# Router of a mixture-of-experts layer on the residual rows with centred weights, one step of the tile loop sooner

### What does this kernel compute?

```python
# x (1250, 1024) float32; 21250 weighted edges make a sparse 1024 x 1024 matrix W
W = zeros((1024, 1024)).at[src, dst].add(edge_weight)
x = x + layernorm(x) @ W.T + bias                      # "x1" in the kernel
h = layernorm(x)                                       # "xln2"
logits = h @ router_w.T                                # 8 experts
top, which = top_k(logits, 2)
gate = softmax(top)
y_e = gelu(h @ w1[e].T + b1[e]) @ w2[e].T + b2[e]      # experts, hidden size 512
x = x + sum over the two experts of gate * y_e
```

### What was edited?

The router now multiplies the residual rows `x1` instead of the normalised rows. Its weights are centred once (each expert's mean over the 1024 columns is subtracted), so a row's mean drops out, and the row's scale is positive and the same for all experts: the order of the logits stays, and the scale is applied inside the exponential of the gates (`gate_exp`). Turn, split, router, route, rank and scatter of a tile stand one step earlier, and the loop has TILES + 1 steps. The gates become a function of their own, behind `rank_slots` but in the last step. The sums for the centring are eight small matmuls in step 0, five small VectorE operations in step 1. Step 1 and 2 have orders of their own on TensorE and VectorE: VectorE does route, rank_slots and gates of tiles 0 and 1 both in step 2.

```diff
@@ def tiles(body)
-            for t in range(TILES + 2):
+            for t in range(TILES + 1):
                 body(t, t % 2)
@@ gpsimd: scales, gnn_tile
                 if c >= 4:
                     pool.wait_ge(S["xln2_done"], c - 3)
+                    pool.wait_ge(S["exp_done"], c - 3)
...
-                if t >= 2:
-                    scatter(t - 2, h)
+                if t >= 1:
+                    scatter(t - 1, 1 - h)
@@ scalar: gnn_tile
                 if t >= 2:
-                    high2(t - 2)
+                    high2(t - 1)
                 if 2 <= t < TILES:
                     high_unit(t - 2)
                 if 1 <= t < TILES - 1:
                     high1(t + 1, 1 - h)
-                if t >= 2:
-                    act.wait_ge(S["nb_done"], t - 1)
-                    if t >= 3:
-                        act.wait_ge(S["gate_done"], t - 2)
-                    act.activation(ex[:], m8[:, 1:2], ACT.Exp, bias=nb[:], scale=1.0 / SCALE).then_inc(S["exp_done"], 1)
-                if t < TILES + 1:
-                    act.wait_ge(S["stats_done"], t + 2)
-                if 1 <= t < TILES + 1:
+                if t == 1:
+                    high2(0)
+                act.wait_ge(S["stats_done"], t + 2)
+                if t == TILES:
+                    gate_exp(t - 1, ab[:, h, 0, 1:2])
+                if t >= 1:
                     norm2(t - 1, 1 - h, ab[:, h, :, 1])
                 if t < TILES - 2:
                     norm1(t + 2, h, ab[:, h, :, 0])
+                if 1 <= t < TILES:
+                    gate_exp(t - 1, ab[:, h, 0, 1:2])
+
+            def gate_exp(t, scale):
+                act.wait_ge(S["nb_done"], t + 1)
+                if t >= 1:
+                    act.wait_ge(S["gate_done"], t)
+                act.activation(ex[:], nb[:], ACT.Exp, scale=scale).then_inc(S["exp_done"], 1)
@@ vector
+            def centre_router():
+                dve.wait_ge(S["rw_summed"], 1)
+                T_(dve.tensor_scalar(rmean[:, 0, :], psR[:, 0:E], 1.0 / D, None, ALU.mult))
+                T_(dve.scalar_tensor_tensor(rmean[:, 1, :], psR[:, E:2 * E], 1.0 / D, rmean[:, 0, :], ALU.mult, ALU.add))
+                T_(dve.scalar_tensor_tensor(rw[:], rw[:], SCALE, rmean[:, 1, :].unsqueeze(1).to_broadcast([P, KB, E]),
+                                            ALU.mult, ALU.subtract))
+                T_(dve.tensor_copy(rws[:, :, 0:E], rw[:]))
+                dve.tensor_tensor(rws[:, :, E:2 * E], rw[:], rws[:, :, 0:E], ALU.subtract).then_inc(S["rws_done"], 1)
@@ route: its last part becomes gates(t, h)
-                dve.tensor_scalar(nb[:], m8[:, 0:1], -1.0 / SCALE, None, ALU.mult).then_inc(S["nb_done"], 1)
+                dve.tensor_scalar(nb[:], m8[:, 1:2], m8[:, 0:1], 1.0 / SCALE, ALU.subtract, ALU.mult).then_inc(S["nb_done"], 1)
...
+
+            def gates(t, h):
+
+                K = c_rt.link
                 dve.wait_ge(S["exp_done"], t + 1)
@@ residual
                     dve.wait_ge(S["xln2_done"], t - 1)
+                    dve.wait_ge(S["t2_done"], t - 1)
@@ vector: gnn_tile
-                if 1 <= t < TILES + 1:
+                if t >= 1:
                     residual(t - 1, 1 - h)
+                if t == 1:
+                    low1(2, 0)
+                if t == 2:
+                    route(0, 0)
+                if t >= 1:
                     dve.wait_ge(S["x1_done"], t)
                     bn(x1[:, 1 - h, :], 1)
                     aggr(t + 1, 1, 1, True)
-                if t >= 2:
-                    low2(t - 2)
+                if t == 1:
+                    centre_router()
+                if t >= 1:
+                    low2(t - 1)
                 if 2 <= t < TILES:
                     low_unit(t - 2)
+                if t == 2:
+                    rank_slots(0, 0)
+                    gates(0, 0)
                 if t >= 2:
-                    route(t - 2, h)
-                if 1 <= t < TILES - 1:
+                    route(t - 1, 1 - h)
+                if 2 <= t < TILES - 1:
                     low1(t + 1, 1 - h)
-                if t >= 2:
-                    rank_slots(t - 2, h)
+                if t == TILES:
+                    gates(t - 1, 1 - h)
+                    rank_slots(t - 1, 1 - h)
+                elif t >= 2:
+                    rank_slots(t - 1, 1 - h)
+                    gates(t - 1, 1 - h)
                 if t < TILES:
                     start_stats(t + 2)
@@ tensor: turn2, gnn_tile
             def turn2(t, h):
-                pe.wait_ge(S["xln2_done"], t + 1)
-                pe.wait_ge(S["lo1_done"], min(t + 3, TILES))
+                pe.wait_ge(S["x1_done"], t + 1)
+                pe.wait_ge(S["lo1_done"], 3 if t == 0 else min(t + 2, TILES))
                 if t >= 1:
                     pe.wait_ge(S["lo2_done"], t)
-                turn(xln2r[:, h, :], S["t2_done"])
+                turn(x1[:, h, :], S["t2_done"])
...
                     products(0, 0, (KB - 1,))
+                    pe.wait_ge(S["rws_done"], 1)
+                    for k in range(KB):
+                        ins = pe.matmul(psR[:, 0:2 * E], ones, rws[:, k, :], start=(k == 0), stop=(k == KB - 1))
+                    ins.then_inc(S["rw_summed"], 1)
                     return
-                if 2 <= t < TILES:
+                if t == 1:
+                    turn1(2, 0)
+                    products(1, 1, (4, 5))
+                    turn2(0, 0)
+                    products(1, 1, (6, 7))
+                    pe.wait_ge(S["rws_done"], 2)
+                    router_mm(0)
+                    return
+                if t < TILES:
                     pe.wait_ge(S["lo1_done"], t + 1)
                     pe.wait_ge(S["x1_done"], t - 1)
                     products(t, h, (0, 1))
-                if t >= 2:
-                    turn2(t - 2, h)
-                if 2 <= t < TILES:
+                turn2(t - 1, 1 - h)
+                if t < TILES:
                     products(t, h, (2, 3))
                 if t == 2:
-                    pe.wait_ge(S["rws_done"], 1)
-                if t >= 2:
-                    router_mm(t - 2)
+                    rank(0, 0)
+                router_mm(t - 1)
                 if t < TILES - 1:
                     turn1(t + 1, 1 - h)
                 if t < TILES:
                     products(t, h, (4, 5))
-                if t >= 2:
-                    rank(t - 2, h)
+                rank(t - 1, 1 - h)
                 if t < TILES:
                     products(t, h, (6, 7))
```

More of the change, by code:

```diff
@@ L191, in build_program @@
         rws = sb("rws", [P, KB, 2 * E], F16)
+        rmean = sb("rmean", [P, 2, E], F32)
         bn6 = sb("bn6", [P, 2, 2, 6], F32)
@@ L250, in build_program @@
                        router_done
-                       nb_done exp_done gate_done mask_done rank_done slot_done count_done table_done spare_done spare_turned
+                       nb_done exp_done gate_done mask_done rank_done slot_done rw_summed count_done table_done spare_done spare_turned
                        rws_done lists_set mcum_zero gidx_done b1_in b1_turned b1T_done
@@ L399, in _ @@
                     sp.dma_start(rows[tile_start(u):tile_start(u) + P, :], xln2r[:, u % 2, :]).then_inc(row_out[u % 2], 16)
-            sp.wait_ge(S["t2_done"], TILES)
+            sp.wait_ge(S["xln2_done"], TILES)
             for h in range(2):
@@ L628, in norm2 @@
                 if t >= 2:
-                    act.wait_ge(S["t2_done"], t - 1)
                     act.wait_ge(row_out[h], 16 * (t // 2))
@@ L1262, in turn1 @@
                 if t >= 3:
-                    pe.wait_ge(S["lo2_done"], t - 2)
+                    pe.wait_ge(S["lo2_done"], t - 1)
                 turn(xlnr[:, h, :], S["t1_done"])
```

### What did one profiled run look like?

How to read it: one execution, slowest core, us unless ns; L and a number is a source line. 1 busy time by engine, 2 the same in 40 slices (tenths; PEclk the granted TensorE clock), 3 DMA queues, 4 the chain that set the end, 5 groups by cost and what they waited for, 6 DMA issues and landing times.

```text
span 512.9 us, 9807 instructions
## 1 busy us (share of the span) xinstructions
PE 427.2 (83%) x2624; PEld 254.3 (50%) x2625; DVE 316.9 (62%) x650; ACT 266.2 (52%) x419; POOL 167.8 (33%) x363
## 2 busy tenths in 40 slices
PE   1065778699899999621899999999999999999990
PEld 0044545245455555310665656656566575665640
DVE  3969997567988877753555473754737557375120
ACT  1569998244344443220654764748557495564310
POOL 5567000244756655524202314023140321402121
PEclk9999899999999999955699999999999999999996
DMA  5013432579898998413955959869598695905224
GB/s 182 7 35 70 143 78 65 147 248 316 265 289 230 270 262 226 148 52 94 294 198 148 307 172 280 264 180 310 138 297 257 192 293 136 308 17 69 41 42 66
DMA packets 38817, 91.48 MB, mean 178 GB/s; under 512 B 8796, under 2 KB 17774, under 8 KB 38766
## 3 DMA queue, kind: packets, MB, share of 16 engines
q1 hardware_dynamic: 25982, 62.51, 36.1%
q0 software_dynamic: 8224, 27.31, 25.4%
q10 hardware_dynamic: 4576, 1.24, 1.1%
HBM read 65.31 MB, written 21.73 MB: 170 GB/s over the span
## 4 chain that ended last, share of the span: by engine, by line
PE 50%; DMA 1%; ACT 0%; POOLq 0%; DVE 0%; issue 0%; ACTq 0%
PE psW L1435 22%; PE psA L1454 16%; PE psW L1454 8%; PE psT L1420 3%; DMA arena<-rows,gidx 1%; PE psA L1420 0%; POOLq L113 0%; DVE xln L1178 0%; ACT xln L709 0%; PE psW L1420 0%; ACT xTs L702 0%; ACTq L709 0%; POOLq L526 0%
## 5 line engine op out<-in xcount | busy, mean ns | idle before, releaser
L1435 PE MATMUL psW<-xTs,arena 128*128 128x336 f16 x768 | 112.1, 308 | 1.0 <-ACT xTs L702 1.0
L1435 PEld LDWEIGHTS psW<-xTs,arena 128*128 (+1 forms) x768 | 75.7, 99 | 37.0 <-issue 1.2
L1204 DVE SCALAR_TENSOR_TENSOR arena<-staging,arena 128x1024 f32 x56 | 66.1, 1222 | 45.0 <-ACT arena L721 44.7
L1454 PE MATMUL psA<-arena,xin 128*128 (+3 forms) x384 | 85.5, 379 | 0.0
L527 POOL DMA_INDIRECT out<-xb,dest_i x16 | 25.1, 1571 | 179.3 <-ACT xb L709 179.3
L1454 PEld LDWEIGHTS psA<-arena,xin 128*128 128x128 f16 (+1 forms) x384 | 40.9, 107 | 38.6
L1296 PE MATMUL psW<-arena,xTs 128*128 128x512 f16 x240 | 54.5, 379 | 2.7 <-issue 2.7
L1296 PE MATMUL psA<-arena,xTs 128*128 128x512 f16 x240 | 55.2, 379 | 1.4 <-DMA arena<-staging 1.4
L721 ACT ACTIVATE arena<-staging 128x1024 f32 x56 | 56.0, 1046 | 0.1
L574 ACT ACTIVATE arena<-arena,whi 128x128 f16<-128x128 f16 x144 | 43.8, 391 | 16.1 <-DVE arena L852 16.1
L1272 PE MATMUL psW<-arena,xTs 128*128 x256 | 37.7, 294 | 16.7 <-issue 15.8
(11 more groups left out here) (181 smaller groups left out, 595.2 us busy)
## 6 DMA issues: line engine op xcount, KB each, us to landing
staging<-w1u SPq DMA_DIRECT2D x32, 512.0 KB, 5.1
staging<-w2u SPq DMA_DIRECT2D x32, 512.0 KB, 5.8
xb<-bias SPq DMA_DIRECT2D x10, 512.0 KB, 8.2
xb<-x POOLq DMA_DIRECT2D x10, 512.0 KB, 8.1
out<-arena SPq DMA_DIRECT2D x10, 512.0 KB, 7.6
rows<-staging SPq DMA_DIRECT2D x10, 512.0 KB, 4.4
xin<-x SPq DMA_DIRECT2D x8, 512.0 KB, 5.6
arena<-b SPq DMA_DIRECT2D x8, 512.0 KB
```

Source lines behind the costliest of these rows:

```text
L1204: dve.scalar_tensor_tensor(base[:, 1, :], staging[:, u, :], SCALE, base[:, 0, :], ALU.mult, ALU.subtract).then_inc(S["lo_done"], 1)
L1435: ins = pe.matmul(psH[:, f], slot[:, wpart, k // 2, cols], xsT[:, part, k, :], start=(k == 0 and part == 0 and wpart == 0), stop=(k == KB ...
L1454: ins = pe.matmul(psY[p][0:n, b, :], hT[:, part, f, first:first + n], slot[:, wpart, RING + f, b * HALF:(b + 1) * HALF], start=(f == 0 and ...
```

### How fast was the old version?

| | before |
|---|---|
| time, median of 3 runs | 515.25 us (514.47 to 516.48) |
| the profiled execution's own time | 514.71 us |
| its span in the trace | 512.9 us |
| mean granted TensorE clock | 0.956 |
| PE busy | 427.2 us (83%) |
| DVE busy | 316.9 us (62%) |
| ACT busy | 266.2 us (52%) |
| POOL busy | 167.8 us (33%) |

### Did it help?

New time over old: 1.0083, so slower.

| | before | after |
|---|---|---|
| time, median | 514.58 us (514.19 to 516.48, 7 runs) | 519.11 us (518.23 to 520.49, 7 runs) |
| ratio, 95% interval | 1 | 1.0083 [1.0064, 1.0103] |
| span of the profiled execution | 512.9 us | 518.0 us |
| mean granted TensorE clock | 0.956 | 0.954 |

The change makes the kernel slower by 0.83%. The stretch behind the last product became shorter, as forecast; the tile loop became longer by more than that.

What follows compares the result with a forecast made beforehand. TensorE was taken to bound the row-tile loop at 12.6 us a step, and a chain through several engines the stretch behind the last product. The gain of 7.8 - 1.9 - 1.0, so 4.9 us, gave 510.2 us (507.3 to 512.8).

Steps and rivals of the forecast that it cites:

- The tail becomes 7.8 us shorter: Behind the last product: gates and slots come at about 9.6 us instead of 17.4, 7.8 us less.
- VectorE's 15 us of work in step 2: Step 2 of the tile loop: two routes on VectorE, about 15 us in a 12.6 us step, 1.4 us of delay.
- the moved work: TensorE's full stretch: one tile's turn, router matmuls and centring sums add 1.6 to 2 us, minus a 1.34 us stall.
- The bias transfer gives 2.9 us of slack back: The third residual waits for this transfer, which gives back 2.9 us of VectorE's extra work in step 2.
- The exponential behind both normalisations: Steps 4 to 7: residual at about 1.7 us into the step, turn some 0.25 us late, 1 us in four steps.
- The way to the other side: Loop through VectorE, ScalarE and GpSimd exceeds 12.6 us, over 1 us in each of eight steps, near 518 us; slower: chance 0.05.
- the 4.9 us of the sum: Whole kernel: net gain forecast as 7.8 - 1.9 - 1.0, so 4.9 us.

### Why was the prediction wrong?

Forecast were 510.2 us (507.3 to 512.8), faster; measured were 519.11 us and a ratio to before of 1.0083 [1.0064, 1.0103], slower.

**The main cause.** The router weights of the residual rows leave the row's scale out, and the change puts it back inside the exponential of the gates. So VectorE's gates now wait for ScalarE's exponential, and that for GpSimd's scales; the next residual stands behind the gates in VectorE's order, and TensorE's next turn needs the residual. Before, the exponential took only the logits and stood ahead of ScalarE's wait for the scales, so the gates did not wait for the scales of their step, and neither did the residual behind them. In step 2 GpSimd was late by 7.2 us, because the scatter of tile 0 stood ahead of the scales in its order and waited for gates that VectorE makes only after the low parts of the next tile. TensorE idled 6.04 us, and then ran 6.3 us at a granted clock of 0.54, about the 1.2 GHz level. Step 3 grew from 14.1 to 21.7 us. What shows the cause: with the exponential moved ahead of both normalisations, but still waiting for the scales, the kernel took 516.23 us; with that wait taken away as well (the row's scale left out of the gates of tiles 1 to 8), and the scatter still in the way, it took 511.15 us, and TensorE's idle ahead of the third turn was gone. In the traces of these two, 4.3 us of the difference lie in step 3, and 0.8 us ahead of it, with a lower granted clock at 96 to 104 us in the first. With nothing left out, but the gates of tiles 1 to 7 and the scatters of tiles 0 to 7 one step later, so that neither residual nor scales stand behind them, it took 511.86 us, a ratio to before of 0.9941 [0.9922, 0.9961].

Point by point:

- *The tail becomes 7.8 us shorter.* Right: from the end of the last product to the gather it fell from 25.4 to 17.2 us, by 8.2 us. The exponential did wait for the scales and the slots stood 9.3 us behind the product, for 9.6 forecast.
- *VectorE's 15 us of work in step 2 make the third residual 1.4 us late, and the loop grows by 1.9 us for this and the moved work.* This step failed. The third residual came 8.3 us later (135.12 us, before 126.80), and by the start of step 4 the lag was 11.7 us: 2.3 by the start of step 2 (0.8 of it with a granted clock of 0.79 instead of 1.00 at 96 to 104 us), 1.9 in step 2, 7.6 in step 3. The amount of work was right: from the residual of step 2 (113.91 us) to the third residual it is 21.2 us, of which 6.29 are VectorE's wait for the exponential and 14.9 the rest. Without the wait the residual would have stood at about 128.8 us, 2.0 us later than before, by these rows. So the term that was wrong is the wait, which the sum had at nothing. I had added up VectorE's operations of step 2 as if none of them waited, and never asked when GpSimd could start the scales whose result the exponential had come to need.
- *The bias transfer gives 2.9 us of slack back.* It gave nothing in the kernel after, since the residual was held by VectorE's wait for the exponential and not by the transfer. With gates and scatters a step later, step 3 lasts 12.60 us instead of 14.1, so 1.5 us of it are real.
- *The exponential behind both normalisations costs 0.25 us in each of four steps, 1 us.* About right as a sum: two steps lost 0.47 us each. In step 3 the same place cost more: with the exponential ahead, the third residual came at 132.97 us and not at 135.12.
- *The way to the other side: GpSimd's scales later by its scatters, in a loop through the three engines, over 1 us in each of eight steps, near 518 us.* GpSimd's scales late by its scatters were indeed what happened, but in one step of 7.6 us and not as a loop that costs 1 us in each of eight; that 518 us lies so near to the 519.11 measured is chance. I had given it too small a chance, for it needed only one wait that could be read off the diff: a scatter at the end of GpSimd's step 1 whose gates VectorE makes in step 2.

That one engine's work is held by what stands ahead of it is what the Trainium skill says in "TensorE: Matmul & The Clock Gate", section "Architectural detail: the array is 16× 32×32, not 1× 128×128": ScalarE and VectorE take their instructions strictly in order, and GpSimd does so for each of its cores. The trace agrees: the statistics stood at 118.73 us and the scales began only at 125.92, directly behind the second scatter; with tile 0's scatter put behind them they began at 120.05 us, 0.2 us behind their statistics.

What is left of the gain when the waits are gone is 0.6%, 3 us, and not the 4.9 us of the sum (which gives 510.35 us from the 515.25 of the kernel before, where the forecast has 510.2; nothing hangs on the difference). In the kernel with gates and scatters a step later the last product ends 3.3 us later than before, where I had 1.9 and 1.0 us. Of the 3.3 us, 2.7 stand by the start of step 4, 0.8 of them again with the lower clock at 96 to 104 us, and 0.6 come in step 9. The gather starts 4.5 us sooner than before. The 1 to 1.5 us between that and the ratio's 3 us are within the spread of the ten executions (510.01 to 513.77 us), whose fastest was the profiled one.

### What carries over to other kernels?

When a change moves a factor out of a product and into a later operation, it adds an edge between engines; follow that edge back to the engine that makes the factor, and look at everything that stands ahead of it in that engine's order. A sum of one engine's busy times is only the least that a step can take when that engine also waits for another. In a pipelined loop, put what only the tail needs (gates, scatters) behind what the next step needs, and treat the first steps, where two tiles' work meets in one step, on their own.

### What did the runs show of the hardware?

- An idle stretch of 6.04 us of TensorE was followed by 6.3 us at a granted clock of 0.54; behind one of 3.10 us, in the kernel with tile 0's scatter put behind the scales, a turn also took 1.97 us, while behind a wait of 2.24 us, with the exponential moved ahead of the normalisations as well, it took 1.09 us. So a wait of 6 us cost 9. The length of the last wait alone does not decide it: in the kernel before, the last turn of the loop took 1.97 us behind a wait of only 1.41 us, with 0.9 us of matmuls in the 8 us ahead of it:

```profile
221.53 1.97 PE L1255 MATMUL psT<-k,staging 128*128 128x128 f32 x8 [1.41 <-ACT staging L631]
```

- In the kernels with this change the products at 96 to 104 us ran at a granted clock of 0.79 in five of seven profiled executions (24 products in up to 7.03 us, where the kernel before took 5.47 us), ahead of anything that the edits touch; in the other two, and in the one profiled execution of the kernel before, it was 1.00. The idle just ahead of these products was 2.2 to 2.9 us where the clock fell and 2.6 to 2.8 us where it did not. By the start of step 2 the lower clock had cost about 0.8 us. What decides it stays open.
- A scatter's issue took GpSimd about 1.03 us in the mean, with another 0.30 us to the next, and two tiles' four scatters in a row held it from 131.63 to 137.01 us, 5.4 us.
